# State space scan: in 5 of 16 rows the product with B is made on GpSimd from a broadcast copy, and TensorE's order of picking and adding is turned round there

## What was changed

In the rows 2, 5, 8, 11 and 14 of each half (`by_pool`), GpSimd makes both products with B. It reads the row from `b_rows`, a copy on all partitions that a DMA brings from DRAM (10 more loads of 512 KB beside the 32 of C), and does so four units ahead, after its product with C of that unit. VectorE only scans those units. In such a row the first unit's decay goes into the PSUM buffer of the picked B row, whose first columns VectorE clears. TensorE doesn't pick that row; it picks the next one after the first scan of the row, and adds states after that. `h_state` has 6 slots instead of 4.

```diff
--- before.py
+++ after.py
@@ -389,7 +389,7 @@
 def state_space(nc, m):
 
     w = m.w
-    UNITS, SLOTS, ROWS_AHEAD = CH * NST, 4, 8
+    UNITS, SLOTS, ROWS_AHEAD, B_AHEAD, LEAD = CH * NST, 6, 8, 3, 4
     with ExitStack() as own:
         def sb(name, shape, dt=F32):
             return own.enter_context(nc.sbuf_tensor(name, shape, dt))
@@ -407,18 +407,34 @@
         t_abs = sb("t_abs", [P, CH, HT])
         du = m.xn[:].rearrange("p (c a) d -> p c (a d)", c=CH)
         cs = sb("c_rows", [P, ROWS_AHEAD, HT])
+        bs = sb("b_rows", [P, B_AHEAD, HT])
         hs = sb("h_state", [P, SLOTS, HT])
         bcr, bcr2 = hs[0:96, 0, :], hs[0:96, 1, :]
         dt_in = hs[0:DTR, 2, :]
         y = t_abs
         s = sems(nc, own, "ss_set ss_pool ss_xs ss_u ss_res ss_gate ss_dt ss_xd ss_dtin ss_split ss_z ss_expn ss_abs "
                           "ss_sp ss_relu ss_delta ss_du ss_pick ss_crow ss_cput ss_zero ss_da ss_dbu ss_h ss_hc ss_acc "
-                          "ss_y ss_o ss_x ss_stats ss_power " + " ".join(f"ss_cgot{i}" for i in range(ROWS_AHEAD)))
+                          "ss_y ss_o ss_x ss_stats ss_power " + " ".join(f"ss_cgot{i}" for i in range(ROWS_AHEAD)) +
+                          " ss_dbp ss_zrow " + " ".join(f"ss_bgot{i}" for i in range(B_AHEAD)))
         c_got = [s[f"ss_cgot{i}"] for i in range(ROWS_AHEAD)]
-        c_dram = nc.dram_tensor("c_rows_scratch", (HALVES, NST, HT), F32, kind="Internal").ap()
+        b_got = [s[f"ss_bgot{i}"] for i in range(B_AHEAD)]
+        bc_dram = nc.dram_tensor("bc_rows_scratch", (HALVES, 2 * NST, HT), F32, kind="Internal").ap()
         ps = m.ps
         b_row = ps[:, 0:2, :].rearrange("p a b -> p (a b)")
         decay = ps[:, 2:4, :].rearrange("p a b -> p (a b)")
+
+        def decay_of(unit):
+            row, c = divmod(unit, CH)
+            return b_row if by_pool(row) and c == 0 else decay
+
+        def by_pool(row):
+            return row % NST % 3 == 2
+
+        def picked(row):
+            return sum(not by_pool(r) for r in range(row))
+
+        def spread(row):
+            return sum(by_pool(r) for r in range(row))
 
         def acc_banks(c):
             return ps[:, 4 + 2 * c:6 + 2 * c, :].rearrange("p a b -> p (a b)")
@@ -428,14 +444,20 @@
             def _(sp):
                 for half in range(HALVES):
                     sp.wait_ge(s["ss_crow"], half + 1)
-                    sp.dma_start(c_dram[half], c_out[NST:2 * NST, :]).then_inc(s["ss_cput"], 16)
+                    sp.dma_start(bc_dram[half], c_out[:]).then_inc(s["ss_cput"], 16)
                     sp.wait_ge(s["ss_cput"], 16 * (half + 1))
                     for n in range(NST):
                         row = half * NST + n
                         if row >= ROWS_AHEAD:
                             sp.wait_ge(s["ss_hc"], (row - ROWS_AHEAD + 1) * CH)
-                        sp.dma_start(cs[:, row % ROWS_AHEAD, :], on_all_partitions(c_dram[half, n]))\
+                        sp.dma_start(cs[:, row % ROWS_AHEAD, :], on_all_partitions(bc_dram[half, NST + n]))\
                             .then_inc(c_got[row % ROWS_AHEAD], 16)
+                        if by_pool(row):
+                            j = spread(row)
+                            if j >= B_AHEAD:
+                                sp.wait_ge(s["ss_dbp"], (j - B_AHEAD + 1) * CH)
+                            sp.dma_start(bs[:, j % B_AHEAD, :], on_all_partitions(bc_dram[half, n]))\
+                                .then_inc(b_got[j % B_AHEAD], 16)
                 sp.wait_ge(m.late_loaded, 16 * 2)
 
             @block.gpsimd
@@ -447,6 +469,16 @@
                     nc.gpsimd.affine_select(out=pick[:], in_=pick[:], compare_op=ALU.not_equal, fill=1.0,
                                             base=-32 * part, pattern=[[-1, NST], [0, P]],
                                             channel_multiplier=1).then_inc(s["ss_pool"], 1)
+                def spread_b(half, unit):
+                    row, c = divmod(unit, CH)
+                    j = spread(row)
+                    pool.wait_ge(s["ss_du"], CH * (half + 1))
+                    pool.wait_ge(b_got[j % B_AHEAD], 16 * (j // B_AHEAD + 1))
+                    if unit >= SLOTS:
+                        pool.wait_ge(s["ss_acc"], unit - SLOTS + 1)
+                    nc.gpsimd.tensor_tensor(hs[:, unit % SLOTS, :], bs[:, j % B_AHEAD, :], du[:, c, :], ALU.mult)\
+                        .then_inc(s["ss_dbp"], 1)
+
                 for half in range(HALVES):
                     for n in range(NST):
                         row = half * NST + n
@@ -457,6 +489,9 @@
                             pool.wait_ge(s["ss_h"], unit + 1)
                             nc.gpsimd.tensor_tensor(hs[:, unit % SLOTS, :], hs[:, unit % SLOTS, :],
                                                     cs[:, row % ROWS_AHEAD, :], ALU.mult).then_inc(s["ss_hc"], 1)
+                            ahead = unit + LEAD
+                            if ahead < UNITS * (half + 1) and by_pool(ahead // CH):
+                                spread_b(half, ahead)
                     for g in range(2 * half, 2 * half + 2):
                         group_power(nc, pool, m, g, s["ss_stats"], s["ss_power"])
 
@@ -504,16 +539,25 @@
                     dve.wait_ge(s["ss_zero"], half + 1)
                     for n in range(NST):
                         row = half * NST + n
-                        dve.wait_ge(s["ss_pick"], row + 1)
+                        if not by_pool(row):
+                            dve.wait_ge(s["ss_pick"], picked(row) + 1)
                         for c in range(CH):
                             unit = row * CH + c
                             h = hs[:, unit % SLOTS, :]
-                            if unit >= SLOTS:
-                                dve.wait_ge(s["ss_acc"], unit - SLOTS + 1)
-                            nc.vector.tensor_tensor(h, b_row, du[:, c, :], ALU.mult).then_inc(s["ss_dbu"], 1)
+                            if by_pool(row):
+                                dve.wait_ge(s["ss_dbp"], spread(row) * CH + c + 1)
+                            else:
+                                if unit >= SLOTS:
+                                    dve.wait_ge(s["ss_acc"], unit - SLOTS + 1)
+                                nc.vector.tensor_tensor(h, b_row, du[:, c, :], ALU.mult).then_inc(s["ss_dbu"], 1)
+                                dve.wait_ge(s["ss_dbu"], picked(row) * CH + c + 1)
+                                if c == CH - 1 and n + 1 < NST and by_pool(row + 1):
+                                    nc.vector.memset(b_row.rearrange("p (b t) -> p b t", b=HB)[:, :, 0:1], 0.0)\
+                                        .then_inc(s["ss_zrow"], 1)
                             dve.wait_ge(s["ss_da"], unit + 1)
-                            dve.wait_ge(s["ss_dbu"], unit + 1)
-                            nc.vector.tensor_tensor_scan(h, decay, h, 0.0, ALU.mult, ALU.add).then_inc(s["ss_h"], 1)
+                            if by_pool(row) and c == 0:
+                                dve.wait_ge(s["ss_zrow"], spread(row) + 1)
+                            nc.vector.tensor_tensor_scan(h, decay_of(unit), h, 0.0, ALU.mult, ALU.add).then_inc(s["ss_h"], 1)
                     dve.wait_ge(s["ss_acc"], UNITS * (half + 1))
                     for c in range(CH):
                         nc.vector.tensor_tensor(y[:, c, :], acc_banks(c), gate[:, c, :], ALU.mult).then_inc(s["ss_y"], 1)
@@ -606,10 +650,13 @@
                                              start=True, stop=False, skip_group_check=True)
                     for n in range(NST):
                         row = half * NST + n
+                        if by_pool(row):
+                            pe.wait_ge(s["ss_h"], row * CH + 1)
+                            pick_row(row + 1)
                         if n:
                             add_state(row * CH - 1)
-                        pe.wait_ge(s["ss_dbu"], (row + 1) * CH)
-                        if n + 1 < NST:
+                        if n + 1 < NST and not by_pool(row) and not by_pool(row + 1):
+                            pe.wait_ge(s["ss_dbu"], picked(row + 1) * CH)
                             pick_row(row + 1)
                         add_state(row * CH)
                     if half + 1 < HALVES:
@@ -681,9 +728,13 @@
                         row = half * NST + n
                         for c in range(CH):
                             unit = row * CH + c
-                            if n or c:
+                            if by_pool(row) and c == 0:
+                                act.wait_ge(s["ss_zrow"], spread(row) + 1)
+                            elif by_pool(row):
+                                act.wait_ge(s["ss_h"], unit - 1)
+                            elif n or c:
                                 act.wait_ge(s["ss_h"], unit)
-                            nc.scalar.activation(decay.rearrange("p (b t) -> p b t", b=HB)[:, :, 1:],
```

(1 more changed line is left out.)

## What the kernel has to compute

```python
x_dbl = u @ W_x
delta = softplus(x_dbl[..., :dt_rank] @ W_dt + b_dt)
Bm = x_dbl[..., dt_rank:dt_rank + n]
Cm = x_dbl[..., dt_rank + n:]
deltaA = exp(delta[..., None] * A)
deltaB_u = delta[..., None] * Bm[:, :, None, :] * u[..., None]
hs = _ssm_scan(deltaA, deltaB_u)        # h[t] = deltaA[t] * h[t-1] + deltaB_u[t]
y = einsum('bldn,bln->bld', hs, Cm) + u * D
```

## Where the time went without the edit

| what | value |
|---|---|
| median of the runs | 1312.33 us |
| the profiled execution's own time | 1312.78 us |
| its span in the trace | 1311.5 us |
| VectorE busy | 799.5 us (61%) |
| TensorE matmul busy | 943.8 us (72%) |
| ScalarE busy | 463.4 us (35%) |
| GpSimd busy | 470.1 us (36%) |
| scan, line 516 | x64, 146.6 us, mean 2290 ns |
| product with B on VectorE, line 513 | x64, 76.7 us, mean 1199 ns |
| product with C on GpSimd, line 458 | x64, 150.5 us, mean 2352 ns |

### Its profile

How to read it: one execution, slowest core, us unless ns; L and a number is a source line. 1 busy time by engine, 2 the same in 40 slices (tenths; PEclk the granted TensorE clock), 3 DMA queues, 4 the chain that set the end, 5 groups by cost and what they waited for, 6 DMA issues and landing times. The chain is left out here.

```text
span 1311.5 us, 17633 instructions
## 1 busy us (share of the span) xinstructions
PE 943.8 (72%) x6018; PEld 568.1 (43%) x6018; DVE 799.5 (61%) x1682; ACT 463.4 (35%) x884; POOL 470.1 (36%) x378
## 2 busy tenths in 40 slices
PE   1956678666678839558888795893368888796793
PEld 1312224122336615435555354781245565354782
DVE  4189964999633461677776576336556665576434
ACT  3243323333121233015556584120024445484120
POOL 3146650566421340474420202673612110202572
PEclk9989999899989969759999798897579999899798
DMA  5042001320081000153431301111342430001122
GB/s 208 2 161 80 16 1 49 129 73 7 0 219 38 2 0 0 43 144 80 105 96 23 129 1 33 39 51 38 85 122 68 117 84 18 1 1 33 35 52 73
DMA packets 66942, 80.63 MB, mean 61 GB/s; under 512 B 5344, under 2 KB 57544, under 8 KB 64168
## 3 DMA queue, kind: packets, MB, share of 16 engines
q1 hardware_dynamic: 63912, 73.47, 19.2%
q0 software_dynamic: 2944, 6.04, 1.7%
HBM read 60.05 MB, written 19.01 MB: 60 GB/s over the span
## 5 line engine op out<-in xcount | busy, mean ns | idle before, releaser
L1326 DVE TENSOR_REDUCE at_max<-psum 128x4 f32<-128x1024 f32 (+1 forms) x128 | 147.1, 1162 | 105.4 <-PE psum L1139 105.3
L458 POOL TENSOR_TENSOR h_state<-h_state,c_rows 128x1024 f32<-128x1024 f32 x64 | 150.5, 2352 | 139.2 <-DVE h_state L516 139.2
L569 PE MATMUL psum<-h_state,ident 128*128 128x512 f32 x256 | 129.9, 632 | 68.0 <-POOL h_state L458 67.9
L288 POOL TENSOR_TENSOR ln_rstd<-ln_var_eps,minus_half 128x4 f32<-128x4 f32 x44 | 45.6, 1038 | 339.3 <-DVE ln_var_eps L281 339.3
L1431 ACT ACTIVATE at_e<-psum 128x1024 f32<-128x1024 f32 (+1 forms) x128 | 122.8, 960 | 110.6 <-PE psum L1166 109.8
L516 DVE TENSOR_TENSOR_SCAN h_state<-psum,h_state 128x1024 f32<-128x1024 f32 x64 | 146.6, 2290 | 6.6
L686 ACT ACTIVATE psum<-delta,pack_early 128x1020 f32<-128x1020 f32 x64 | 71.4, 1115 | 153.7 <-DVE h_state L516 153.2
L569 PEld LDWEIGHTS psum<-h_state,ident 128*128 128x128 f32 x256 | 44.6, 194 | 143.9 <-POOL h_state L458 106.7
L1139 PE MATMUL psum<-at_k_stack,at_q_stack 96*128 96x256 bf16 (+1 forms) x512 | 86.2, 288 | 5.5 <-DMA at_k_stack<-at_k_parts 5.5
L1166 PE MATMUL psum<-at_q_stack,at_k_stack 128*128 128x256 bf16 (+1 forms) x512 | 81.4, 271 | 7.4 <-DVE at_max L1326 7.4
L1180 PE MATMUL psum<-at_e,at_v 128*32 128x256 f32 (+1 forms) x1024 | 78.4, 380 | 0.4 <-ACT at_v L1446 0.3
(11 more groups left out here) (311 smaller groups left out, 1959.8 us busy)
## 6 DMA issues: line engine op xcount, KB each, us to landing
c_rows<-c_rows_scratch SPq DMA_DIRECT2D x32, 512.0 KB, 3.9
at_k_parts<-at_qk_parts SPq DMA_DIRECT2D x48, 192.0 KB, 6.7
at_q_stack<-at_q_parts SPq DMA_DIRECT2D x48, 192.0 KB
at_k_stack<-at_k_parts SPq DMA_DIRECT2D x16, 576.0 KB
toeplitz<-kernel_scratch SPq DMA_DIRECT2D x8, 1024.0 KB, 11.0
e_w<-in_m_w_dram SPq DMA_DIRECT2D x2, 2048.0 KB, 10.0
at_q_parts<-at_qk_parts SPq DMA_DIRECT2D x16, 192.0 KB, 4.2
pack_late<-in_late_dram SPq DMA_DIRECT2D x1, 2807.0 KB, 11.8
```

The source lines that it names most:

```text
L458: nc.gpsimd.tensor_tensor(hs[:, unit % SLOTS, :], hs[:, unit % SLOTS, :], cs[:, row % ROWS_AHEAD, :], ALU.mult).then_inc(s["ss_hc"], 1)
L569: ins = nc.tensor.matmul(ps[:, 4 + 2 * c + q, :], m.ident[:], hs[:, unit % SLOTS, q * BANK:(q + 1) * BANK], start=False, stop=False, skip_ ...
L1326: nc.vector.tensor_reduce(mx[:, i, GS * j:GS * j + GS], slot_heads(("sq", s, i))[:, :, 0:key_end[i]], AX.X, ALU.max).then_inc(k["mx"], 1)
```

## Forecast, written ahead of the run

VectorE was taken to bound the stage, saving 11.3 us per half, 22.7 in all; with GpSimd ending each half 1 to 3 us late, 19 us remained likeliest, giving 1293.3 us, range 1288 to 1300.

## Timing with the edit

New time over old: 0.9852, so faster.

The change makes the kernel faster: 1293.81 us median (1292.3 to 1294.71, 4 runs) against 1312.76 us before (1311.75 to 1315.57, 4 runs). That is 19.0 us less. The ratio is 0.9852, 95% interval 0.9823 to 0.9881, or 15.6 to 23.2 us. It was predicted at 1293.3 us, in a range from 1288 to 1300.

A forecast was written before the change was run, and what follows sets the result against it.

The forecast's parts named there:

- The second place for the decay: In rows without VectorE products, a second PSUM buffer keeps ScalarE's decay of 1.1 us out of the way.
- VectorE's row: A row without products costs VectorE two scans and small hand-overs, 4.75 us in place of 7.02.
- end each half 1 to 3 us late: GpSimd, with 42 products per half at 2.35 us plus hand-overs, may finish each half 1 to 3 us late.
- a wait that the prediction had ruled out: the pick: TensorE's pick of the next row comes during the second scan of a row without products.
- the sum: Over both halves of the stage, likeliest savings are 9.5 us each, 19 in all, giving 1293.3 us.
- The VectorE term: Ten product-free rows save VectorE 11.3 us per half, 22.7 us in all, if nothing else holds it.
- the loss put down to GpSimd: GpSimd ending the halves late lowers the saving from 22.7 us to 19 in all.
- The strongest way to the slower side: GpSimd's queued products cost 0.4 us of hand-over, bounding each half at 115.6 us: 1321 us; chance of slower 0.04.
- That GpSimd's and VectorE's operations wouldn't slow each other: In the stage, GpSimd's products keep their length within 12 ns beside products and scans, so no mutual slowing is expected.

The follow-up runs named there:

- the four experiments: The change with: products back on VectorE, 1310.94 us; decay in one place, 1311.78; first unit's addition also behind the pick, 1290.94; no products in the 5 rows, 1282.08.
- the two fastest experiments: The change with the first unit's addition also put behind the pick, 1290.94 us; the change without products with B in the 5 rows, 1282.08 us.

## Looking back

### Why the prediction was right

**The main cause.** The stage is a loop that VectorE bounds, and the change takes 20 products of 1.20 us out of it; the two halves, each from the start of its first to the end of its last product with C, shrink from 111.0 us to 100.2 and 100.7. With every other part of the change kept and the products given back to VectorE, the kernel took 1310.94 us, a ratio of 0.9987 (0.9973 to 1.0002) to the old kernel, against 0.9852 (0.9823 to 0.9881) for the change. So the extra slots, the earlier pick and the loads of B rows give nothing of their own.

**The second place for the decay was named as what keeps ScalarE out of the way: right, and it is a condition of the whole gain.** With the decay always in one place, and GpSimd making the products, the kernel took 1311.78 us (ratio 0.9988, 0.9971 to 1.0005). Each scan of these rows then waited 1.24 us for ScalarE, where 1.20 us of product had been. In the old loop the 1.11 us decay was free because the product hid it.

**VectorE's row was put at 4.75 us: too long.** It measures 4.37 us, with the two scans 2.18 us apart from start to start and almost nothing else. With that the ten rows save 26.5 us, not 22.7. A kernel that made no product at all in these rows had halves of 98.1 us, 25.9 us less than before in all: most of the other units start 3.54 us apart there, where 3.51 stood before. 25.9 us is what VectorE's side alone allows.

**GpSimd was expected to end each half 1 to 3 us late, through a hand-over of 0.05 to 0.1 us: this step failed.** Its queued products of 2.35 us start 2.30 us apart, so 42 of them need 96.8 us, less than VectorE's share, and its last product of the first half waited 1.13 us for VectorE. GpSimd doesn't set the end of a half.

**What took its place was a wait that the prediction had ruled out: the pick.** The prediction had the pick of the next row come in time during the second scan of a row without products. It did in four of the ten rows; the other six lost 4.6 us. TensorE works its queue in order, and ahead of the pick stands the addition of the first unit of the row before, which waits for a product of GpSimd. GpSimd now makes products with B ahead of that one, so in all ten rows the addition starts 1.3 us after the row's first scan. In a kernel without the GpSimd products with B it starts 0.84 us before that scan; there the waits were gone and the stage was 4.7 us shorter.

GpSimd's lateness alone wasn't enough. Where the granted clock was 1.00, addition and pick took 1.98 and 0.60 us, and the pick ended 0.65 us before VectorE needed it. In the row shown above with 0.54 they took 2.81 and 1.06 us, and VectorE waited 0.55 us; over addition and pick the clock was 0.57 to 0.66 in all six rows with a wait. That the low clock alone would have cost nothing is an estimate, since the kernel without GpSimd's products with B added at the full clock in all ten rows (1.98 us each). At worst, addition and pick took 4.2 us together with the change. Started 0.84 us before the first scan, they would end 3.4 us after its start, and VectorE needs the pick at 4.37. What makes the clock fall in one row and not in another stays open: TensorE had stood idle for 2.63 us before six of the ten additions, and it kept 1.00 in two of these.

**So the sum came out right partly by luck.** The VectorE term was too small by 3.2 us (22.7 against 25.9), and the loss put down to GpSimd, 3.7 us, was nearly the 4.6 us lost to the pick. The stage gave 21.2 us where 19 had been said, the profiled span 20.5 and the medians 19.0. The strongest way to the slower side, 0.4 us of hand-over behind each product on GpSimd, had no part in it.

**That GpSimd's and VectorE's operations wouldn't slow each other: right for this kernel.** GpSimd's products with C measured 2331 to 2372 ns after and 2342 to 2354 before, and its products with B 2344 to 2364. The Trainium skill's "GPSIMD Engine Reference", section "Elementwise — side-by-side cycle accounting", gives GpSimd a time 1.96 times VectorE's for an addition of two fp32 tensors twice as long; here, for a product, 2352 against 1199 ns is 1.96 too. The same page's section "Specifications" says that GpSimd contends with VectorE instructions that have two SBUF inputs. The loop's VectorE instructions all have one input in PSUM, and no row of the change shows contention. In the kernel whose VectorE makes the product from the loaded row in SBUF, GpSimd's product beside it took 3.23 us instead of 2.35, so the trace agrees.

**What stays open.** The time after the stage is the same code in all kernels, and yet took 954.2 to 964.1 us in the six profiles: 962.2 before, 964.0 after, 964.1, 960.0, 956.8 and 954.2 in the four experiments. Part of it goes with TensorE's clock: the stretch of the second large attention took 231 us at a granted 0.85 before, 233 at 0.84 after and 228 at 0.86 in each of the two fastest experiments. What sets the clock's course there wasn't tried. So differences of a few microseconds between whole times, such as 1282.08 us where 1289 was expected for the kernel without the products, can't be laid to the stage; the stage's own times can, though each rests on one profile.

### What to carry to other kernels

When work leaves the bounding engine, ask what had been hidden beneath it. Here ScalarE's 1.11 us decay would have taken back the whole 1.20 us of each product, had it not been given a second buffer. An engine that is filled to just under the pace of the loop needn't set the pace to cost time: it runs late, and what stands behind its results in another engine's queue has less room. Here 0.65 us of room was left at TensorE's full clock, and none at the lower one. Moving one instruction up in such a queue can move the wait to the next one: with one addition put behind the pick, VectorE waited 7.6 us for picks in place of 4.6.

### What the hardware showed that was not expected

- GpSimd's queued elementwise products have no gap: with durations of 2.35 us they start 2.30 us apart.
- Two scans on VectorE, one behind the other and ready, start 2.18 us apart (107.89 and 110.07 us), though scans are listed with 2.27 to 2.29 us.

```profile
110.07 2.27 DVE L560 TENSOR_TENSOR_SCAN h_state<-psum,h_state 128x1024 f32<-128x1024 f32 x1
```

- A VectorE product of 1.20 us with both operands in SBUF, which had started 0.16 us earlier, held GpSimd's product of 2.35 us up to 3.23 us; with one operand in PSUM it didn't. The Trainium skill's "SBUF — State Buffer", section "SBUF: two separate sides", says that the one that starts first holds the shared ports for the whole instruction; the 0.88 us added, of 1.04 us of overlap, bear that out nearly in full.
